# A gated spectral layer with a token scan on one core: the gates' bias folded into the weights, and a row's last sum made by accumulating DMA transfers inside SBUF

### Which function is being tuned?

```python
xn = _ln_c(x)                                   # over the 128 channels
forget_gate = sigmoid(xn @ Wf + bf + 2.0)
input_gate  = sigmoid(xn @ Wi + bi)
delta       = softplus(xn @ Wd + bd) * 0.1
inp_r = delta_r * input_gate_r * (Br * x_r - Bi_ * x_i)
inp_i = delta_i * input_gate_i * (Br * x_i + Bi_ * x_r)
def step(h, _):                                 # 16 steps from zero
    h_r, h_i = h
    return (fg_r * (Ar*h_r - Ai*h_i) + inp_r, fg_i * (Ar*h_i + Ai*h_r) + inp_i), None
x = x + concatenate([h_r, h_i])
t = tokens(x)
t = t + ffn(_ln_t(t))                           # batch norm, then a sigmoid recurrence over tokens
```

### What was edited?

First, the gates' bias. Before, each batch had one bfloat16 product that put the bias into PSUM (its float32 value cut into three bfloat16 rows) and the gate product added to it. After, the last row of the weights is subtracted from every row of them, and the bias is written in its place; a normalised row sums to zero over its channels, so the product is the same with the last channel replaced by one. The last partition of `xn_t` is set to one at the start, and the copies write the other 127 partitions.

Second, the sum `x + matrix_part + scalar_part`. Before, TensorE made it with three identity products for each of four groups, and ScalarE copied it back over `x`. After, GpSimd issues four accumulating transfers from SBUF to SBUF a row, each of eight batches (512 KB): the matrix part of either half onto `x`, then the scalar part of either half. The second two wait for the first two; the readers of the sum wait for the second two. The waits of `bx` and of the store are moved accordingly. The declarations, semaphores and counts that go with this are left out.

```diff
@@ -213,7 +210,8 @@
             @block.sync
             def _(sp):
                 for dst, src in ((ident[:, :], ident_in), (wg[:, :], gate_w), (taps_sb[:, :], taps),
-                                 (pick[:, :], row_pick), (bias_all[:, :], gate_b.partition_broadcast(P))):
+                                 (w_last[:, :], gate_w[P - 1, :].partition_broadcast(P)),
+                                 (bias_all[:, :], gate_b.partition_broadcast(P))):
                     sp.dma_start(dst, src).then_inc(setup_loaded, 16)
                 x_rows = x.rearrange("b r w c -> r w b c")
                 x1_rows = x1_dram.rearrange("(r w) b c -> r w b c", w=P)
...
@@ -233,8 +231,9 @@
                         load(1, X[1])
                         return
                     if has_last(r):
-                        sp.wait_ge(x1_copied, NGRP * r)
-                        sp.sem_inc(sync_step, 1)
+                        for h in range(2):
+                            sp.wait_ge(x1_ready[h], 16 * r)
+                            sp.sem_inc(sync_step, 1)
                         sp.dma_start(x1_rows[bass.ds(r - 1, 1)].rearrange("o w b c -> w (o b) c"),
                                      x_of(m, -1)[:, :, :]).then_inc(x1_stored, 16)
                         sp.wait_ge(norm2_ready, r)
...
@@ -277,20 +276,11 @@
                         if from_row(r, 0):
                             pe.wait_ge(xnt_ready, NGRP * (r + 1))
                         nc.tensor.matmul(psT[:, :, :].rearrange("p a b -> p (a b)")[:, 0:5 * H], E[:, :], taps_sb[:, :], start=True, stop=True).then_inc(coef_sums, 1)
-                    if has_last(r):
-                        for g in range(4):
-                            if g < 2:
-                                pe.wait_ge(squares, square_at(r - 1, "scalar_coef", g))
-                            else:
-                                pe.wait_ge(x1_copied, NGRP * (r - 1) + g - 1)
-                            pe.wait_ge(chain, chain_at(r - 1, "scalar_part", g // 2))
-                            add_up(g % 2, g, x_of(m, -1), PAS[(m + 1) % 2], VV).then_inc(x1_sums, 1)
-
                     def bx(g):
                         if g >= 2:
                             pe.wait_ge(chain, chain_at(r, "inp", g - 2))
                         elif has_last(r):
-                            pe.wait_ge(x1_copied, NGRP * (r - 1) + g + 3)
+                            pe.wait_ge(squares, square_at(r - 1, "scalar_coef", g))
                         pe.wait_ge(chain, chain_at(r, "b_cross", g // 2))
                         add_up(g % 2, g, PA, PBuf).then_inc(bx_sums, 1)
 
...
@@ -324,8 +314,7 @@
                         if from_row(r, 0) or g >= 1:
                             pe.wait_ge(gate_read, NGRP * (r + 1) + g)
                         for b in range(4):
-                            nc.tensor.matmul(psG[:, b, 0:3 * C], ones_bf[0:32, :], bias_rows[0:32, :], start=True, stop=False)
-                            last = nc.tensor.matmul(psG[:, b, 0:3 * C], XNT[:, 4 * g + b, :], wg[:, :], start=False, stop=True)
+                            last = nc.tensor.matmul(psG[:, b, 0:3 * C], XNT[:, 4 * g + b, :], wg[:, :], start=True, stop=True)
                         last.then_inc(gate_sums, 1)
 
                     if has_chain(r):
...
@@ -413,6 +402,19 @@
                         FG = FGS[m % 2]
                         return TT(dst[:, :, :], FG[:, :, 0:H], FG[:, :, H:C], op)
 
+                    if has_last(r):
+                        x_last = x_of(m, -1)
+                        for h in range(2):
+                            pool.wait_ge(chain, chain_at(r - 1, "matrix_part", h))
+                            pool.sem_inc(pool_step, 1)
+                            nc.gpsimd.dma_start(x_last[:, h * HB:(h + 1) * HB, :], PAS[(m + 1) % 2][:, h * HB:(h + 1) * HB, :],
+                                                accum_op=ALU.add).then_inc(part_added[h], 16)
+                        for h in range(2):
+                            pool.wait_ge(chain, chain_at(r - 1, "scalar_part", h))
+                            pool.wait_ge(part_added[h], 16 * r)
+                            pool.sem_inc(pool_step, 1)
+                            nc.gpsimd.dma_start(x_last[:, h * HB:(h + 1) * HB, :], VV[:, h * HB:(h + 1) * HB, :],
+                                                accum_op=ALU.add).then_inc(x1_ready[h], 16)
                     if has_chain(r):
                         pool.wait_ge(gate_read, NGRP * (r + 1))
                         if from_row(r, 1):
...
@@ -537,6 +539,7 @@
 
                     def lnx(first):
 
+                        act.wait_ge(x1_ready[first // HB], 16 * r)
                         for b in range(first, first + HB):
                             last = nc.scalar.activation(LNX[:, b, 0:C], x_of(m, -1)[:, b, :], ACT.Identity,
                                                         bias=nmr2[:, b:b + 1], scale=rstd2[:, b:b + 1])
...
@@ -544,16 +547,9 @@
 
                     def xnt(g):
                         act.wait_ge(xn_turned, NGRP * (r + 1) + g + 1)
-                        nc.scalar.activation(four(XNT, g), psT[:, :, :], ACT.Identity).then_inc(xnt_ready, 1)
-
-                    if has_last(r):
-                        for g in range(NGRP):
-                            if g == 2:
-                                between()
-                            act.wait_ge(x1_sums, NGRP * (r - 1) + g + 1)
-                            nc.scalar.activation(four(x_of(m, -1), g), psA[g % 2][:, :, :], ACT.Identity).then_inc(x1_copied, 1)
-                    else:
-                        between()
+                        nc.scalar.activation(four(XNT, g)[0:C - 1], psT[0:C - 1, :, :], ACT.Identity).then_inc(xnt_ready, 1)
+
+                    between()
                     if has_next(r):
                         inverse_root(vsum, log_var, guess, var1_ready, r + 2, log1_done, guess1_ready)
                         act.wait_ge(norm1_ready, r + 2)
...
@@ -629,25 +625,24 @@
                 V.memset(mag_eps[:, :], SPECTRAL_EPS)
                 V.memset(radius[:, :], SPECTRAL_RADIUS)
                 V.memset(minus_one[:, :], -1.0)
-                V.memset(ones_bf[:, :], 1.0)
+                V.memset(XNT[:, :, :], 1.0)
                 step(V.memset(LNX[:, :, :], 0.0))
 
-                v.wait_ge(setup_loaded, 16 * 5)
+                v.wait_ge(setup_loaded, 16 * SETUP_LOADS)
 
                 V.tensor_scalar(taps_sb[64:P, H:2 * H], taps_sb[64:P, H:2 * H], -1.0, None, ALU.mult)
                 V.tensor_scalar(taps_sb[0:64, 3 * H:4 * H], taps_sb[0:64, 3 * H:4 * H], -1.0, None, ALU.mult)
                 V.tensor_scalar(taps_sb[64:P, 4 * H:5 * H], taps_sb[64:P, 4 * H:5 * H], -1.0, None, ALU.mult)
                 V.memset(LNX[:, :, C:C + 1], 1.0)
 
+
+
+                V.tensor_tensor(wg[:, :], wg[:, :], w_last[:, :], ALU.subtract)
                 step(V.tensor_scalar(bias_all[:, 0:C], bias_all[:, 0:C], 2.0, None, ALU.add))
-                step(V.tensor_copy(bias_part[:, :], bias_all[:, :]))
-                V.tensor_tensor(bias_rest[:, :], bias_all[:, :], bias_part[:, :], ALU.subtract)
-                step(V.tensor_scalar(bias_rows[:, :], bias_part[:, :], pick[:, 0:1], None, ALU.mult))
-                step(V.tensor_copy(bias_part[:, :], bias_rest[:, :]))
-                step(V.tensor_tensor(bias_rest[:, :], bias_rest[:, :], bias_part[:, :], ALU.subtract))
-                step(V.scalar_tensor_tensor(bias_rows[:, :], bias_part[:, :], pick[:, 1:2], bias_rows[:, :], ALU.mult, ALU.add))
-                step(V.tensor_copy(bias_part[:, :], bias_rest[:, :]))
-                step(V.scalar_tensor_tensor(bias_rows[:, :], bias_part[:, :], pick[:, 2:3], bias_rows[:, :], ALU.mult, ALU.add))
+                V.tensor_scalar(bias_all[:, :], bias_all[:, :], ident[:, P - 1:P], None, ALU.mult).then_inc(setup, 1)
+                v.wait_ge(setup, 3)
+                V.tensor_tensor(wg[:, :], wg[:, :], bias_all[:, :], ALU.add).then_inc(setup, 1)
+                v.wait_ge(setup, SETUP_STEPS)
 
                 def batches(h):
                     return slice(0, NB) if h is ALL else slice(h * HB, (h + 1) * HB)
...
@@ -712,6 +707,10 @@
                         at("trace1", lambda h: TT(pair(TR1, h), pair(FSUM, h), cf(0), M))
                         at("det1", lambda h: TT(pair(DT1, h), pair(FPROD, h), cf(3), M))
 
+                    if has_chain(r) and has_last(r):
+                        for h in range(2):
+                            v.wait_ge(x1_ready[h], 16 * r)
+
                     inp = lambda g: TT(four(VV, g), psA[g % 2][:, :, :], four(IG, g), M)
                     fah = lambda g: TT(four(PA, g), psA[g % 2][:, :, :], four(FG, g), M)
                     a_straight = lambda h: TT(full(PA, h), full(VV, h), cf2(0, True), M)
...
@@ -722,10 +721,11 @@
                         at("a_straight", a_straight, [0])
                         at("a_cross", a_cross, [0])
                     if has_last(r):
```

(16 more changed lines are left out.)

### Where does the old version spend its time?

How to read it: one execution, slowest core, us unless ns; L and a number is a source line. 1 busy time by engine, 2 the same in 40 slices (tenths; PEclk the granted TensorE clock), 3 DMA queues, 4 the chain that set the end, 5 groups by cost and what they waited for, 6 DMA issues and landing times. The chain is left out here.

```text
span 9407.3 us, 120271 instructions
## 1 busy us (share of the span) xinstructions
PE 8394.6 (89%) x29198; PEld 4477.4 (48%) x29198; DVE 7386.8 (79%) x13300; ACT 6080.2 (65%) x12788; POOL 3711.3 (39%) x6789
## 2 busy tenths in 40 slices
PE   7889888889888889888888888898888887999998
PEld 3444444444444444444444444444444444888887
DVE  6888888888888888888888888888888886666665
ACT  5666666666666666666666666666666665555554
POOL 3444444444444544444444444444454442000000
PEclk9999999999999999999999999999999998999999
DMA  1111111111111111111111111111111111788887
GB/s 31 38 38 35 36 35 36 38 38 33 38 33 38 38 38 33 38 33 38 38 38 34 38 33 38 38 38 34 38 33 38 38 38 38 181 203 203 201 199 168
DMA packets 901434, 562.57 MB, mean 60 GB/s; under 512 B 68304, under 2 KB 884304, under 8 KB 884304
## 3 DMA queue, kind: packets, MB, share of 16 engines
q1 hardware_dynamic: 900688, 554.61, 21.8%
HBM read 283.94 MB, written 270.53 MB: 59 GB/s over the span
## 5 line engine op out<-in xcount | busy, mean ns | idle before, releaser
L328 PE MATMUL ps_gate<-gate_w,xn_t 128*128 128x384 f32 x4096 | 1882.8, 542 | 0.0
L269 PE MATMUL ps_add<-prod_a,ident 128*128 128x512 f32 x3072 | 1714.5, 642 | 4.0 <-DVE inp_vec L715 4.0
L414 POOL TENSOR_TENSOR forget_prod<-forget 128x1024 f32<-128x1024 f32 x128 | 395.9, 3093 | 2205.3 <-ACT soft L502 2205.3
L534 ACT ACTIVATE xn<-x_row,nmr_x,rstd_x 128x128 f32<-128x128 f32 x2048 | 826.7, 481 | 542.2 <-POOL nmr_x L406 542.2
L269 PE MATMUL ps_add<-prod_b,ident 128*128 128x512 f32 x2048 | 1155.3, 648 | 0.0
L342 PE MATMUL ps_turn<-ident,xn 128*128 128x128 f32 x2048 | 421.5, 343 | 665.1 <-ACT xn L534 662.7
L269 PEld LDWEIGHTS ps_add<-prod_a,ident 128*128 128x128 f32 x3072 | 608.3, 211 | 557.5 <-issue 523.1
L541 ACT ACTIVATE ln_x<-x_row,nmr_x,rstd_x 128x128 f32<-128x128 f32 x2048 | 817.1, 499 | 1.6 <-POOL nmr_x L406 1.6
L342 PEld LDWEIGHTS ps_turn<-ident,xn 128*128 128x128 f32 x2048 | 327.6, 180 | 1020.7 <-ACT xn L534 770.0
L1100 ACT ACTIVATE y_t<-ps_z,vec 128x256 f32<-128x256 f32 x1056 | 499.4, 473 | 456.8 <-PE ps_z L1034 456.8
L715 DVE TENSOR_TENSOR inp_vec<-ps_add,in_gate 128x512 f32<-128x512 f32 x512 | 340.0, 683 | 568.3 <-PE ps_add L269 568.3
(11 more groups left out here) (179 smaller groups left out, 18488.5 us busy)
## 6 DMA issues: line engine op xcount, KB each, us to landing
x_block<-x_dram SPq DMA_DIRECT2D x264, 512.0 KB, 5.8
x_row<-in_x_dram SPq DMA_DIRECT2D x256, 512.0 KB, 5.3
x_dram<-x_row SPq DMA_DIRECT2D x128, 1024.0 KB, 3.9
out_dram<-out_half SPq DMA_DIRECT2D x1024, 128.0 KB, 3.1
dft_row<-in_dft_dram SPq DMA_DIRECT2D x128, 64.0 KB, 5.1
norm_block<-norm_dram SPq DMA_DIRECT2D x132, 16.0 KB, 3.9
norm_dram<-rstd_x SPq DMA_DIRECT2D x128, 8.0 KB, 1.4
norm_dram<-nmr_x SPq DMA_DIRECT2D x128, 8.0 KB, 1.4
```

Source lines behind the costliest of these rows:

```text
L269: last = nc.tensor.matmul(psA[bank][:, :, :], ident[:, :], four(t, g), start=t is terms[0], stop=t is terms[-1])
L328: last = nc.tensor.matmul(psG[:, b, 0:3 * C], XNT[:, 4 * g + b, :], wg[:, :], start=False, stop=True)
L414: return TT(dst[:, :, :], FG[:, :, 0:H], FG[:, :, H:C], op)
L534: last = nc.scalar.activation(XN[:, b, :], x_of(m, 1)[:, b, :], ACT.Identity, bias=nmr1[:, b:b + 1], scale=rstd1[:, b:b + 1])
```

### What were the times without the change?

| what | value |
|---|---|
| median time of the runs | 9408.14 us |
| span of the profiled execution | 9407.3 us |
| TensorE (PE) busy | 8394.6 us, 89% |
| VectorE (DVE) busy | 7386.8 us, 79% |
| ScalarE (ACT) busy | 6080.2 us, 65% |
| GpSimd (POOL) busy | 3711.3 us, 39% |
| `ps_gate<-bias_rows,ones_bf` (L327) | 678.7 us busy, 2048 products of 331 ns |
| `ps_gate<-gate_w,xn_t` (L328) | 1882.8 us busy, 4096 passes of 542 ns |

### What was predicted before the run?

The order through GpSimd was taken to bind the first stage. A row gains 1.0 us and loses 3.5 us; 2.5 us times 127 rows is about 310 us, giving 9720 us, between 9200 and 10080 us.

### What happened to the run time?

Run time stayed within half a per cent, up by 0.35%.

| | before | after |
|---|---|---|
| median time | 9408.23 us | 9439.24 us |
| ratio | | 1.0035, 95% interval 1.0024 to 1.0047 |
| span of the profiled execution | 9407.3 us | 9437.3 us |
| TensorE busy | 8394.6 us | 6581.9 us |
| VectorE busy | 7386.8 us | 7781.2 us |

The kernel is 31 us slower, though TensorE lost 1813 us of work.

A forecast was written before the change was run, and what follows sets the result against it.

The forecast's parts named there:

- That GpSimd's queue binds, and that the transfers hold it up: First stage: the binding order runs through GpSimd; the transfers put two round trips into its queue ahead of its forget product.
- the forget product 3.5 us later: GpSimd's product of the forget gates: fourth transfer issue ends near 3021.5, so the product starts 3.5 us later than before.
- the round trip: Accumulating transfers in GpSimd's queue: 512 KB was taken to land 5.3 us after issue, as a load from DRAM does.
- GpSimd's share: GpSimd's own time for issuing each accumulating transfer, estimated at 1 to 2 us.
- VectorE has no slack to give: VectorE in a first-stage row: it already waits for the chain through GpSimd, so it has no slack; no size given.
- a row gains 1.0 us: Gate group between VectorE's two waits: four bias products fewer at 0.26 us each, about 1.0 us a row.
- the 312 that were forecast: Whole kernel: a net loss of 2.5 us a row times 127 rows, about 310 us slower.
- The gate read brought forward: Gates ahead of GpSimd's start: fewer bias products bring the gate read, and so GpSimd's start, forward by another 1.0 us.
- The freed sums: Twelve matmul pairs and four ScalarE copies leave TensorE's sums; they free time mostly where these engines later wait anyway.

### Why was the prediction wrong in size?

**Main cause of the measured outcome.** Two effects of about 2.9 us a row cancel. GpSimd's moments, which release the next row's normalisation, end 2.92 us later: 1.68 us because the accumulating transfers hold up GpSimd's queue, 1.24 us because VectorE runs beside the moments and slows them. Behind them TensorE's stretch is 2.84 us shorter, by the bias products that are gone and by a clock that comes back sooner. With the transfers alone the kernel took 9737.7 us (333 us more than before), with the bias change alone 9293.5 us (111 us less), with both 31 us more.

**That GpSimd's queue binds, and that the transfers hold it up: right.** The forecast put the forget product 3.5 us later; it starts 2.0 us later. The transfers land after 5.1 us, close to the 5.3 of a load of that size before, so the round trip was right. The term that was too long is GpSimd's share, an estimate of 1 to 2 us for each issue. GpSimd spends 0.86 us on one, and its next instruction starts 0.56 us after the start of the last. From the second matrix half to the forget product that gives 6.8 us (3009.43 to 3016.22), where the forecast had 8.2 (3013.34 to 3021.5). Moving the second pair of transfers behind the forget gates took the kernel from 9439 to 9330 us. The Trainium skill, DMA: Bandwidth & Descriptors, "Anatomy of one DMA", gives a fixed 2.0 us plus bytes over 436 GB/s, which would be 3.2 us for 512 KB as an estimate; the trace has 5.1 for an accumulating transfer inside SBUF.

**A term that was left out: VectorE slows GpSimd.** From the end of the forget sum to their own end the moments take 11.55 us instead of 10.31. That makes up by luck for most of the delay that was forecast too long: 2.92 us in all, where 3.5 were forecast. ScalarE is done sooner (it reads the gates sooner and no longer copies the sum back), so VectorE's softplus starts at 7.5 us of the row and not at 9.8, and the operations from there on run beside the moments. With VectorE's softplus held back until GpSimd had the variance of the next row, the moments took 9.17 us and the changed kernel 9210 us. This is no matter of the transfers: with the bias change alone the moments also took 11.50 us. The Trainium skill, SBUF — State Buffer, "Who interferes with whom", says that a VectorE instruction with two SBUF inputs contends with a GpSimd instruction that reads SBUF; the traces agree, with 0.22 us for such an operation of GpSimd alone and 1.1 beside one of VectorE. The forecast also said that VectorE has no slack to give. Behind the moments it has none, since what comes later there makes the row longer; ahead of their end it had 5 us.

**The same term answers why the halves do not add up.** Their sum would be 222 us slower, and both together are 31. Each half alone already lets the softplus start sooner and pays those 1.2 us a row; together they pay them once, which is about 1.2 times 127, or 152 of the 191 us. This is worked out from the medians of a row and not from a run of its own. The rest lies behind the moments, where the halves give back 1.97 and 0.42 us alone and 2.84 together.

**The step that failed: "a row gains 1.0 us".** The forecast took four bias products at 0.26 us, from one's start to that of its gate product, as all that is gained on the path. That term was mis-sized, and a second one, TensorE's clock, was put at nothing: 2.84 us came back in the typical row.

The first part is the gate group. At the start of a row a group without bias products takes 2.58 us from its first product to the next work of TensorE (3007.18 to 3009.76) where it took 4.32 (3011.38 to 3015.70), so a group saves 1.74 us and not 1.0. The group that lies on the path takes 2.88 us to the next turns instead of 4.33, with a short wait for ScalarE in it, and gains 1.45. With the bias change alone it gains the same.

The second part is the granted clock behind TensorE's gap. It is 0.50 (1.2 GHz) until about 3041.5 in the kernel before, 5.9 us after TensorE's restart at 3035.55, and until about 3037.8 in the changed one, 3.2 us after its restart at 3034.56 (worked out from mean clocks of 0.92 over 3041 to 3044 and 0.87 over 3037 to 3040; the level above is 1.00, 2.4 GHz). From the restart to the first gate product TensorE does the same work in both kernels, and takes 6.38 us in the typical row instead of 7.70, 1.32 less.

The test is TensorE kept busy in the gap by products that nothing reads. With them the kernel before took 9137 us and the changed one 9407 us: with the clock up behind the gap in both, the change costs 270 us. That is close to the 312 that were forecast, but partly by luck: the moments end 2.9 us later and not 3.5, and the bias is worth 0.65 us and not 1.0, since with a quick TensorE ScalarE's copy ends last there.

Why the clock returns sooner in the changed kernel stays open. A longer gap alone does not do it: TensorE stood still 4.8 us ahead of the restart in the kernel before, 13.1 in the changed one and 15.8 with the transfers alone, and the clock was back after 5.7, 3.2 and 5.1 us.

**The gate read brought forward: worth nothing.** The forecast named it as another 1.0 us, outside its sum. With the bias change alone GpSimd's forget product starts 2.6 us sooner, runs beside VectorE's products, takes 5.6 us instead of 3.0, and the forget sum ends at 9.03 us of the row as before (9.02).

**The freed sums: off the path, as forecast.** The transfers alone take TensorE's sums and ScalarE's copies away, and only 0.42 us a row comes back behind the moments, 0.30 of it where the clock is back sooner. The 1813 us that TensorE is less busy did not make the kernel faster, and VectorE still waits for TensorE's other sums.

**What the rows do not cover.** The spans differ by 30.0 us. The rows give 37 us more (0.29 us times 127; the typical row gives 0.09, the rest are longer ones in between), the start up to the first matrix product 16.5 less, the end of the stage 2.6 less. The second stage, which nothing in the diff touches, takes 12.2 us more (1475.3 against 1463.1). The other kernels with the transfers were also 8 to 13 us slower there than one without them on the same chip; the cause was not looked for.

### What carries over to other kernels?

Before work moves to an idle engine, look at what stands behind it in that engine's queue: a wait for a transfer's round trip holds up everything issued after it, and an engine at 39% can be the one that binds. Where VectorE and GpSimd share a stretch, let the one with time to spare wait: a 5 us wait on VectorE made this kernel 2.6% faster. When a change takes work off TensorE or moves its gaps and the time is not what the sums say, compare the granted clock of the stretch behind the gap in both kernels, and time both with the gap filled: here the clock alone was worth 1.3 us a row.

### What did the runs show of the hardware?

- An accumulating transfer of 512 KB inside SBUF lands 5.1 us after issue and takes 0.86 us of GpSimd, whose next instruction starts 0.56 us after the start of the issue.
- GpSimd's two-operand operation of 1024 elements takes 2.98 us where it runs mostly beside VectorE's `bn_stats` and 5.6 us beside its two-operand products, which keep their 2.28 us each. VectorE can be the one that pays: its softplus pair took 5.5 instead of 2.4 us where it ran into GpSimd's forget sum (2.65 us there, 2.36 before).
- A bfloat16 product between float32 ones costs more than its own 0.26 us: four of them made a group of eight float32 passes 1.74 us longer.
- The granted clock behind a gap of TensorE was back after 5.7 us (gap 4.8), 3.2 (13.1) and 5.1 (15.8) in the typical row of three kernels, so a longer gap did not always go with a sooner return.
- 20 useless products a row in a gap of 4.8 us made the kernel before 3.0% faster.
